# Two accumulators used in turn for the relation products of the second relational stage

## The edit

The stage gets two PSUM tiles for the relation products and takes them by the chunk's parity; before a chunk's products TensorE now waits for the copy of the chunk two before and not of the chunk just before. In the first relational stage both names stand for the same single tile and the wait is as it was.

```diff
-                m_ps = ps(tag + "_m_ps", [P, T * D], ctx)
+                m_ps = [ps(f"{tag}_m_ps{k}", [P, T * D], ctx) for k in range(1 if first else 2)] * (2 if first else 1)
...
-                            last = nc.scalar.activation(m[c.k][:, t, :], m_ps[:, t * D:(t + 1) * D], ACT.Copy,
+                            last = nc.scalar.activation(m[c.k][:, t, :], m_ps[c.k][:, t * D:(t + 1) * D], ACT.Copy,
                                                         scale=wcur[c.k][:, t:t + 1])
...
                         ready(pe, parted, c)
-                        ready_prev(pe, m_ready, c)
-                        relation_products(pe, m_ps, by_rel[c.k], which).then_inc(m_made[c.k], 1)
+                        if first:
+                            ready_prev(pe, m_ready, c)
+                        else:
+                            free(pe, m_ready, c)
+                        relation_products(pe, m_ps[c.k], by_rel[c.k], which).then_inc(m_made[c.k], 1)
```

## The computation

```python
def rgcn_conv(x, edge_index, edge_type, W, root, bias):
    seg = dst * R + edge_type
    agg = segment_sum(x[src], seg, n * R).reshape(n, R, d)
    mean = agg / maximum(count(seg), 1.0)
    return einsum('nrd,rdo->no', mean, W) + x @ root + bias   # R = 8, d = 64
h = relu(batch_norm(rgcn_conv(x, edge_index, edge_type, w1, root1, b1)))
out = rgcn_conv(h, edge_index, edge_type, w2, root2, b2)
```

## Baseline

| | before |
|---|---|
| median of 3 executions | 6583.12 us (6562.23 to 6587.65) |
| the profiled execution's own time | 6637.32 us |
| its span | 6635.6 us |
| TensorE busy (PE), mean granted clock | 3950.4 us, 0.652 |
| VectorE busy (DVE) | 4703.5 us |
| ScalarE busy (ACT) | 1893.7 us |
| GpSimd busy (POOL) | 3187.9 us |

### One profiled run, no edit

One profiled execution on the slowest core, in us unless ns is written; L12 is line 12 of the kernel. 1 busy time (PEld: TensorE's weight loads), 2 busy tenths in 40 slices (PEclk: granted clock), 3 DMA queues, 4 the chain that ended last, 5 costly groups with the idle time before them and its releaser, 6 DMA issues. The chain is left out here.

```text
span 6635.6 us, 81539 instructions
## 1 busy us (share of the span) xinstructions
PE 3950.4 (60%) x20302; PEld 3266.6 (49%) x20302; DVE 4703.5 (71%) x9740; ACT 1893.7 (29%) x3738; POOL 3187.9 (48%) x3169
## 2 busy tenths in 40 slices
PE   6425532235765888886000888886888885454543
PEld 3212222222333888886000666665888885444442
DVE  9868856554555888886887788884555555888886
ACT  0013321111111333332333333332222222444443
POOL 7424457767773443340000444433334433777776
PEclk8756665556565677676555788996556656666665
DMA  2136643339895444441223777765778873444442
GB/s 54 32 101 185 188 110 78 79 66 132 135 138 101 107 107 102 101 102 42 73 86 85 138 157 150 151 150 121 189 178 206 196 187 91 109 107 108 109 108 71
DMA packets 569129, 784.56 MB, mean 118 GB/s; under 512 B 242049, under 2 KB 260949, under 8 KB 569046
## 3 DMA queue, kind: packets, MB, share of 16 engines
q1 hardware_dynamic: 463390, 682.90, 30.8%
q0 software_dynamic: 100960, 99.77, 20.9%
q10 hardware_dynamic: 4696, 1.07, 0.1%
HBM read 426.48 MB, written 361.09 MB: 119 GB/s over the span
## 5 line engine op out<-in xcount | busy, mean ns | idle before, releaser
L1795 PE MATMUL rb_m_ps<-wrel,rb_by_rel 128*128 128x64 f32 x3136 | 637.0, 402 | 102.0 <-ACT rb_m L2234 99.0
L1795 PEld LDWEIGHTS rb_m_ps<-wrel,rb_by_rel 128*128 128x128 f32 x3136 | 629.4, 313 | 113.1 <-issue 107.6
L811 POOL DMA_INDIRECT a_g<-sum0b,last_i x392 | 400.7, 1022 | 546.7 <-DVEq L1744 437.3
L811 POOL DMA_INDIRECT rb_g<-sum2a,last_i x392 | 390.8, 997 | 516.1 <-DVEq L2329 394.0
L811 POOL DMA_INDIRECT ra_g<-act,last_i x392 | 376.3, 960 | 439.8 <-DVEq L2329 329.9
L1795 PE MATMUL a_m_ps<-wrel,a_by_rel 128*128 128x64 f32 x3136 | 497.2, 338 | 0.0
L1795 PEld LDWEIGHTS a_m_ps<-wrel,a_by_rel 128*128 128x128 f32 x3136 | 491.6, 252 | 0.0
L811 POOL DMA_INDIRECT cb_g<-sum0a,last_i x392 | 408.4, 1042 | 158.2 <-issue 136.1
L822 POOL DMA_INDIRECT out<-a_y,out_i x392 | 412.7, 1053 | 137.1 <-issue 118.5
L811 POOL DMA_INDIRECT ca_g<-x_info,src_i x392 | 377.5, 963 | 159.8 <-issue 112.9
L811 POOL DMA_INDIRECT a_g<-sum2b,last_i x392 | 383.7, 979 | 119.5 <-issue 119.5
(11 more groups left out here) (592 smaller groups left out, 10834.0 us busy)
## 6 DMA issues: line engine op xcount, KB each, us to landing
x_info<-nf_x SPq DMA_DIRECT2D x48, 528.0 KB
z_nodes<-nf_z SPq DMA_DIRECT2D x49, 512.0 KB, 3.1
rb_nz<-z_nodes SPq DMA_DIRECT2D x49, 512.0 KB, 10.1
nf_x<-in_x SPq DMA_DIRECT2D x48, 512.0 KB
cb_nx<-in_x SPq DMA_DIRECT2D x48, 512.0 KB
x_kept<-cb_ny SPq DMA_DIRECT2D x48, 512.0 KB
rb_nx<-x_kept SPq DMA_DIRECT2D x48, 512.0 KB, 4.7
out<-rb_ny SPq DMA_DIRECT2D x48, 512.0 KB, 3.0
```

Source lines behind the costliest of these rows:

```text
L811: return pool.indirect_dma_start(out=tile, out_offset=None, in_=dram_t, in_offset=bass.IndirectOffsetOnAxis(ap=idx, axis=0))
L1795: last = nc.tensor.matmul(m_ps[:, t * D:(t + 1) * D], by_rel[:, rr, t * P:(t + 1) * P], wrel[:, which, rr, :], start=(rr == 0), stop=(rr = ...
```

## Expected

TensorE was taken to bound the second relational stage. Removing its pauses would save 100 us, or some 50 with slower transposes, less up to 50 for lost fast stretches; 90 us off 6583 was taken, predicting 6493 us, range 6460 to 6545.

## On the chip

Faster: a run takes 3.2% less time than it did.

The changed kernel takes 6370.22 us (median of 4 executions, 6365.78 to 6373.15) against 6585.39 us for the kernel before, run beside it: a ratio of 0.9676, 95% interval 0.9648 to 0.9704. That is 215 us less, where 90 us were forecast.

What follows compares the result with a forecast made beforehand.

Steps and rivals of the forecast that it cites:

- TensorE sets the pace: Second relational stage: TensorE is busy 786.17 of 880 us while VectorE and ScalarE wait for its root products.
- 17.8 us of busy time in every 20: Second relational stage: TensorE's busy time per 20 us, at a granted clock mostly of 0.59.
- the wait of 2.1 us goes in full: Ahead of each chunk's relation products: TensorE's whole 2.1 us wait for ScalarE's accumulator copy disappears.
- no new wait comes up: Relation products: VectorE's input hangs on the same events as before, so only a semaphore wait of the same kind is added.
- 13 us early: Relation products of one chunk: VectorE's input was ready at 4885.1, 13 us before TensorE could go on.
- 48 x 2.1 us = 100 us: Second relational stage: time saved over 48 chunks if the transposes keep their clock.
- 1.1 us of slower transposes: Each chunk's transposes: at half clock without the pause, 1.1 us comes back per chunk and some 50 us of gain remain.
- up to 50 us of lost fast stretches: Second relational stage: short stretches at clock 0.66 to 0.88 may fall away, costing up to 50 us more.
- The strongest way to slower: This stage and what follows: TensorE without pauses is throttled throughout, about 6625 us; chance of slower by over 0.5% 0.02.

## Review

### Why the forecast had the direction right and less than half of the size

**The main cause.** The pause ahead of the relation products made them run at half clock. In the kernel before, TensorE rested 2.1 us between the transposes and the relation products, in wait for ScalarE's copy; the clock, which had just risen to 1.00, fell to 0.50 as the products began, and 39 of 45 chunks ran all of them at half clock (13.7 us in place of 7.3). With the second accumulator 28 of 47 chunks run them at full clock, TensorE's busy time from first to last relation product falls from 842.1 to 634.4 us, and the kernel takes 6370.2 instead of 6585.4 us. Three runs show it. With two accumulators but the old wait the kernel took 6599.7 us, as before; with one accumulator, copied by ScalarE early enough that the wait was gone, it took 6362.6 us. With one accumulator and the wait moved behind the relation products TensorE idled 134 us in that part, more than the 99 us before, and the kernel still took 6380.7 us, with 45 of 47 chunks at full clock.

**What bounds the stage.** The forecast said TensorE sets the pace and its one large idle time is the wait for ScalarE's copy. That was right for the kernel before: 99.0 of 99.1 us of its idle time in that part. (Its 17.8 us of busy time in every 20 are 17.9 in the trace; nothing hangs on it.)

**What goes.** It said the wait of 2.1 us goes in full and no new wait comes up, as VectorE's input for the relation products (`by_rel`) was ready 13 us early. The wait for ScalarE went, but a wait for VectorE of 78.6 us came up; TensorE's idle time fell by 17 us only. The 13 us were slack of a chunk at half clock. At full clock relation products, root products and transposes take 7.4 + 2.0 + 1.0 = 10.4 us, while VectorE and ScalarE need about 14.1 us for theirs (with the wait moved behind the products, `by_rel` began at 4901.40, 4915.49 and 4929.53), so the input is late. Slack has to be reckoned at the speed that the engine will have.

**What it is worth: the step that failed.** The sum was 48 x 2.1 us = 100 us, with the clock as something that could only take back from it: 1.1 us of slower transposes, up to 50 us of lost fast stretches. That the relation products themselves could change clock was not in it. The term missing is TensorE's busy time, which fell by 207.6 us; the term that was there, the idle time, was put at 100 us and fell by 17 us. The up to 50 us that the loss of fast stretches was to cost had no row behind it, and the fast stretches grew instead.

The trace of the kernel before had it: a clock of 0.97 to 1.00 over transposes and pause, 0.50 under the relation products, and one stretch of 20 us at 0.88 in which 124 matmuls were made, against 89 in one at 0.59. Its page also has as many passes of the same shape in the first relational stage, where TensorE was never idle just ahead of them; there one took 280 ns in the mean and not 402, which is a sign and no proof:

```profile
L1795 PE MATMUL rb_m_ps<-wrel,rb_by_rel 128*128 128x64 f32 x3136 | 637.0, 402 | 102.0 <-ACT rb_m L2234 99.0
...
L1795 PE MATMUL ra_m_ps<-wrel,ra_by_rel 128*128 128x64 f32 x3136 | 368.6, 280 | 0.0
```

**The strongest way to slower.** It said that TensorE without pauses would be throttled throughout. The opposite held: fewer rests gave more clock (0.60 to 0.77), and the next stages took 1111 us against 1113 us. A rest three times as long gave the products none: with the node rows prepared in 16 pieces, and so a pause of 6.3 us, none of 46 chunks ran at full clock and the kernel took 6807 us. The Trainium skill, in "TensorE: Matmul & The Clock Gate", section "A second HAM failure mode: psum-queue depth-cycling", tells of a kernel that cycles through PSUM and idles briefly between groups of matmuls, often enough for its clock to oscillate; the traces here agree (between 0.50 and 1.00, 44 falls and 44 rises with a rest of 2.1 us per chunk), and by it the change would have been forecast as worth more than the pause.

**Why it stops at 6370.** The changed kernel, the one with the early copy, the one with the wait moved and one with the wait cut to 1.0 us all take 6363 to 6381 us, though one has 45 chunks at full clock and the others 26 to 29. If every chunk took VectorE and ScalarE the 14.1 us of the three starts above, 49 x 14.1 = 691 us of the 716.5 us would be theirs; this floor is an estimate from one stretch and was not tested. The DMA engines are near it too: their busy share is 0.93 in this part, up from 0.76, and with the wait moved VectorE waited 46.5 us, in 21 times, for loads. So time alone would not show what the moved wait costs; that it costs no clock is shown by the clock of 0.83 and the busy time of 582.5 us. In the changed kernel TensorE also rests for that chain (3.0 us, 26 times), again ahead of the relation products, and 19 chunks still run at half clock.

What stays open is how the chip decides: in the kernel before three pauses of the same 2.2 us did not bring the clock down, and what sets those apart isn't shown.

### What to carry to other kernels

A short regular rest of TensorE is not priced in proportion to its length: here 1.0 us cost next to nothing, 2.1 us cost over 200 us in a stage of 941 us. Look in fine windows at which clock the work behind it runs, and put the rest, if it must be, ahead of the small work under which the clock was seen to rise and not ahead of the long work. Here the rest could also go without a second buffer, by the order of the instructions on the engine that frees the first one. And where the engine that sets the pace may double its speed, reckon each other engine's chain against the new pace.

### What was not expected of the hardware

- In none of the seven traces did the clock rise under relation products of this stage that were more than 1.5 us under way. It seldom fell there: in 5 of the 45 chunks counted in the kernel before. At half clock 64 passes back to back took 13.7 to 13.9 us at 0.50 throughout, without a rise; at full clock they took 7.3 us at 1.00. The Trainium skill, in "TensorE: Matmul & The Clock Gate", section "Part 1: The HAM clock gate", has sustained activity bring the full clock back; under these products it did not, and the measurement decides.
- The clock fell from full to half during rests or at their end, also after rests of 2.1 us, and with a pause of 6.3 us it fell within the pause, after some 5 us of full clock with nothing to do.
- A ScalarE activation of 128x64 from SBUF with a scale and a bias per partition took 338 ns in a row of 16 (5.41 us), one from PSUM with the scale alone 216 ns in a row of 8 (1.73 us); one of 128x1024 took 1.24 us.
